# One batch's first queries, keys and values issued in place of empty steps, one batch part earlier

## The chip, the cores and the metric

The kernel runs on one core of a Trainium2 chip. The metric is the device time of one execution in microseconds (us). Engines are named as in the profile: PE (TensorE, matrix products), DVE (VectorE), ACT (ScalarE), POOL (GpSimd, which issues the gathers) and SP (SyncE, which issues the other transfers).

## The reference, cut to what matters

Two layers on x of shape (8, 256, 64, 64), float32. Layer 0 is a group norm, a 1x1 product to queries, keys and values, a 3x3 neighbourhood attention mixed with a dynamic 3x3 kernel, a 1x1 projection and the residual. Layer 1 is a group norm and a deformable 3x3 convolution: offsets and masks come from a 3x3 convolution, each tap is a bilinear sample at a computed place.

```python
# layer 0
x = x + _L0_conv_ref(_gn(x), w_qkv, w_kg, b_kg, alpha, beta, w_proj)
#   qkv = einsum('oc,bchw->bohw', w_qkv, x); logits of q with 9 shifted k; softmax
#   out = alpha * conv_out + beta * attn_out, then einsum with w_proj
# layer 1
x = x + _L1_conv_ref(_gn(x), w_off, b_off, w)
#   om = conv3x3(x, w_off) + b_off      (18 offsets and 9 masks for each place)
#   v = bilinear sample of x at 9 places, times sigmoid(mask)
#   einsum('bckhw,ock->bohw', v, w)
```

## The kernel before

**Tiling.** A batch is 8 chunks of 512 places (8 image rows); channels are two halves of 128 partitions. For each chunk the front part of a batch does: `xn` (ACT writes the normalised chunk into XN), eight `qkv` steps (PE; ACT copies each out of PSUM one step later, into QB, KP and VP), scores `s`, `ext`, `lg.out`, `lt`, softmax `soft.*`, the placings `sel` and the products `pv`, and the projection `proj`. After the last chunk comes the norm (`n.aggr` to `n.fin`: short steps that hand over between DVE, PE and ACT). Then, for each chunk, the offsets: `pd` (ACT writes the normalised, padded rows into a place of KP), `tp` (PE transposes them, ACT copies them out, SP stores them as a table in HBM), `om` (PE, three steps), `om.out`, `ot`, and the weights `w.*` on DVE.

**The convolution** of a batch goes over 144 pairs of gathered samples: POOL gathers into ten places G, `scale` multiplies a quarter of a sample by its weight (on ACT while layer 0 of the next batch is issued, on DVE while its offsets are), `lerp` (DVE, L1418 and L1425) adds the other three into V (six places, two to a pair), and `turn` does PE's contraction (L792) of an earlier unit, PE's transposes (L999) of this pair, and ACT's copy into VT (L1153). DVE adds the finished chunk to R (L1209).

**The order of work** is one list, made by `order_of_steps`, which every engine follows in its own queue. While the convolution of batch b is issued, the front part of batch b+1 is issued between its steps. Each step has a weight; a step without one, the empty step `IDLE` too, counts LEAST = 4. `alternate` takes one step from each of its streams in turn. `hop(n)` is n empty steps. How much of the front part is issued is set by `fill`:

```python
while done < LEAD + n * total // (4 * UNITS) and step < BURST * total // (4 * UNITS):
    s = next(fr, None)
```

LEAD is 30 and 4 * UNITS is 288; `total` is the sum of the weights of the front part of batch 1, 2868 in this kernel. Around pair m the list has `lerp m`, portion 2m+1, `turn m-1`, the gathers, `scale m+2`, portion 2m+2.

**What the change touches.** The first chunk's `xn` and `qkv` of batch b+1 are a third stream beside the offsets of chunk 6 of batch b. KP has three places: `k_view(g)` and `kv_view(g)` are both KP[g % 3], so keys and padded rows share them by turns, and `pd` of the next chunk stands ahead of `tp` of this one. XN is one place. X[c] holds a chunk of the residual stream.

Of the kernel before, what the change touches and what calls it, by code (L numbers as in the profile page):

```python
# [84 lines left out]


def order_of_steps(NB):


# [108 lines left out]

    def layer0(b):
        for c in range(NCH):  # L200
            if b > 0 and c + 3 < NCH:
                yield ("load_x", b, c + 3)
            now = [mix(b, c)]
            if c + 2 < NCH:
                now.append(qkv(b, c + 2))
            if c + 1 < NCH:
                now.append(scores(b, c + 1) if c + 1 < NCH - 1 else last_scores(b, c + 1))
            if c > 0:
                now.append(project(b, c - 1))
            if b == 0 and c + 1 < NB:  # L210
                now.append(stats1(c + 1))
            yield from alternate(*now)
        if b == 0:
            yield from alternate(hop(LAST), norm(0, 1))
        else:
            yield IDLE
        yield from project(b, NCH - 1)
        yield from norm(1, b)
        if b == 0:
            yield IDLE  # L220

    def offsets(b, c):
        if c + 1 < NCH:
            yield ("pd", b, c + 1)
        yield ("tp", b, c)
        for jj in range(3):
            yield ("om", b, c, jj)
        yield ("om.out", b, c)
        if b + 1 < NB and 1 <= c <= 3:
            yield ("load_x", b + 1, c - 1)  # L230
# [8 lines left out]
    def offset_phase(b):  # L239

        before = iter(())
        yield ("pd", b, 0)
        yield from hop(HOP if b == 0 else NEXT)
        for c in range(NCH):
            beside = [qkv(b + 1, 0)] if c == NCH - 2 and b + 1 < NB else []
            yield from alternate(offsets(b, c), before, *beside)
            before = weights(b, c)
        yield from alternate(before, first_scores(b + 1) if b + 1 < NB else iter(()))
# [205 lines left out]
def build(nc, x, wqk, wv, wn, wkx, bkg, alpha, beta, wproj, woff, boff, wconv,  # L454
# [6 lines left out]
    with ctx:  # L461
# [73 lines left out]
        d_zero = sem("d_zero")  # L535
        d_x = [sem(f"d_x{i}") for i in range(NX)]
        d_st = [sem(f"d_st{i}") for i in range(NST)]
        d_g = [sem(f"d_g{i}") for i in range(NG)]
# [64 lines left out]

        def kv_view(g):
            return KP[g % 3]

# [7 lines left out]
        def need_kv_slot(e, b, c):  # L614

            g = b * NCH + c
            if c >= 3:
                e.wait_ge(*filled(("s", g - 2, EVEN, 3)))
# [5 lines left out]
        def need_pd_slot(e, b, c):  # L624

            g = b * NCH + c
            if c >= 3:
                e.wait_ge(*filled(("om", g - 3)))
            else:
                e.wait_ge(*filled(("s", b * NCH + NCH - 1, EVEN, 3)))  # L630

        def edges_by(b, c):


            return 5 * b + (2, 3, 4, 4, 4, 4, 4, 5)[c]

# [35 lines left out]
        def _(e):  # L672
# [23 lines left out]
            for s in steps:  # L696
# [10 lines left out]
                elif kind == "load_x" and s[1] > 0:  # L707
# [3 lines left out]
                    e.wait_ge(d_s[c], 16 * b)  # L711
                    e.dma_start(X[c][:, :, :], chunk_of(x[b, :, :], c)).then_inc(d_x[c], 16)
                elif kind == "proj.end":
                    b, c = s[1:]
# [63 lines left out]
        def _(e):  # L778
# [17 lines left out]
            for s in steps:  # L796
# [141 lines left out]
                elif kind == "tp":  # L938
# [3 lines left out]
                    e.wait_ge(edge, edges_by(b, c))  # L942
                    flat = kv_view(g)[:, :, :, :].rearrange("p h r w -> p h (r w)")
                    for i, blocks in enumerate(table_blocks(c)):
# [9 lines left out]
                elif kind == "om":  # L954
# [7 lines left out]
                    for n in range(8 * jj, min(8 * jj + 8, 16)):  # L962
# [3 lines left out]
                        mm = e.matmul(BK[banks.place[use]][32 * q:32 * q + 32, :].rearrange("p (r w) -> p r w", w=W),  # L966
                                      s_woff[:, h, tap, :], kv_view(g)[:, h, ky:ky + RO, kx:kx + W], start=(n < 4), stop=False)
                    if jj == 2:

                        for q in range(4):  # L970
                            h, part = divmod(q, 2)
                            r = RO // 2 * part
                            mm = e.matmul(BK[banks.place[use]][32 * q:32 * q + 32, W * r:W * (r + RO // 2)].rearrange("p (r w) -> p r w", w=W),
                                          s_woff[:, h, 8, :], kv_view(g)[:, h, 2 + r:2 + r + RO // 2, 2:2 + W], start=False, stop=True)
                    if jj == 2:
# [33 lines left out]
        def _(e):  # L1009
# [29 lines left out]
            for s in steps:  # L1039
# [6 lines left out]
                elif kind == "xn":  # L1046
                    b, c = s[1:]
                    g = b * NCH + c
                    e.wait_ge(d_x[c], 16 * (b + 1))
                    if c == 0:  # L1050
                        e.wait_ge(nrm, NRM * (1 if b == 0 else 2))
                    if g > 0:
                        e.wait_ge(*filled(("qkv", g - 1, 7)))
                    for h in range(2):
                        a = e.activation(XN[:, h, :], X[c][:, h, :], ACT.Identity, bias=gn1[:, 2, 2 * b + h:2 * b + h + 1],  # L1055
                                         scale=gn1[:, 1, 2 * b + h:2 * b + h + 1])
# [34 lines left out]
                elif kind == "pd":  # L1091
                    b, c = s[1:]
                    g = b * NCH + c
                    gn = gn2[b % 2]
                    PD = kv_view(g)
                    if c == 0:
# [60 lines left out]
        def _(e):  # L1157
# [40 lines left out]
            def add_projection(b, c, oh):  # L1198
                use = ("pj", b * NCH + c, oh)
                e.wait_ge(*filled(use))  # L1200
                e.tensor_tensor(X[c][:, oh, :], BK[banks.place[use]][:, :], X[c][:, oh, :], ALU.add).then_inc(freed(use)[0], 1)

# [8 lines left out]
            for s in steps:  # L1211
# [115 lines left out]
                elif kind == "pd":  # L1327
                    b, c = s[1:]
                    PD = kv_view(b * NCH + c)
                    if c < 3:  # L1330

# [179 lines left out]
```

## Time and profile before

| | |
|---|---|
| time, median of 3 runs | 5222.3 us (5214.76 to 5226.77) |
| the profiled execution, its own time | 5226.31 us |
| its span, first to last instruction | 5224.5 us |
| mean granted clock of TensorE | 0.974 |
| busy share of the span | PE 93%, DVE 84%, ACT 43%, POOL 43% |
| HBM traffic over the span | 277 GB/s |

The span is the profiled execution's own; stretches of it are given in us from its start. Busy shares are means over the whole span and hide that stretches have different limits. A row of the timeline merges instructions of one group that follow each other; in brackets stand the idle time of the engine ahead of it and what ended that.

### The profile page before, as it was taken

Reading aid. Unit: us, or ns where it says so; the run is one execution under the profiler, and the core shown is the slowest. Engines: PE = TensorE matmul, PEld = TensorE weight load, DVE = VectorE, ACT = ScalarE, POOL = GpSimd, SP = SyncE. Lnnn points to the kernel's source line nnn. Section 1 sums busy time; section 2 is a strip of 40 time slices with the busy share of each in tenths; the row PEclk is TensorE's granted clock in tenths of the full one; section 3 lists DMA queues with packets and bytes.
Section 4 is the critical chain, followed back from the end, with each engine's and each line's share of the span. In section 5 each row is a group of like instructions: output and inputs, shape, how many; then the busy total and the mean of one; then the engine's idle time right before and its main releaser. Section 6 shows DMA issues by size and latency. Waiting matters only on the chain. (4 is left out here: it accounts for less than half of the span.)

```text
span 5224.5 us, 79746 instructions
## 1 busy us (share of the span) xinstructions
PE 4864.4 (93%) x26576; PEld 2648.0 (51%) x26576; DVE 4400.1 (84%) x11254; ACT 2232.3 (43%) x5332; POOL 2263.3 (43%) x2311
## 2 busy tenths in 40 slices
PE   7889999999999999999999999999999999998888
PEld 4545554455545555455554555455554455543433
DVE  5748889788897888888898788888888788898888
ACT  2244444344443444434443444434444344443444
POOL 0004444344444444434443444444444344445665
PEclk9989999999999999999999999999999999999899
DMA  5447789778797787978788787887878878798998
GB/s 169 144 145 243 269 278 326 271 262 282 251 348 261 266 278 267 342 246 282 268 287 323 247 281 267 292 309 257 276 262 316 283 267 281 257 324 321 369 378 320
DMA packets 493251, 1451.47 MB, mean 278 GB/s; under 512 B 47525, under 2 KB 117549, under 8 KB 492589
## 3 DMA queue, kind: packets, MB, share of 16 engines
q0 software_dynamic: 331776, 1208.11, 66.6%
q1 hardware_dynamic: 161068, 238.27, 12.8%
q8 instruction: 216, 3.54, 0.3%
q14 instruction: 191, 1.56, 0.1%
HBM read 1309.60 MB, written 136.59 MB: 277 GB/s over the span
## 5 line engine op out<-in xcount | busy, mean ns | idle before, releaser
L773 POOL DMA_INDIRECT G<-table,IDX x2304 | 2262.4, 982 | 2918.1 <-DVE V L1425 2104.9
L792 PE MATMUL ps<-VT,s_wconv 128*128 128x512 f32 x4608 | 2293.3, 622 | 91.8 <-DVE R L1209 50.2
L1425 DVE SCALAR_TENSOR_TENSOR V<-G,WT,V 128x256 f32<-128x256 f32 x4608 | 2021.3, 480 | 123.4 <-DVE V L1425 2.8
L1153 ACT ACTIVATE VT<-ps 128x512 f32<-128x512 f32 x1152 | 686.4, 596 | 2374.2 <-PE ps L999 1994.7
L792 PEld LDWEIGHTS ps<-VT,s_wconv 128*128 128x128 f32 x4608 | 830.9, 195 | 928.8 <-issue 881.6
L1418 DVE SCALAR_TENSOR_TENSOR V<-G,WT 128x256 f32<-128x256 f32 x2304 | 1008.0, 479 | 112.3 <-ACT G L1142 44.0
L999 PEld LDWEIGHTS ps<-s_ident,V 128*128 128x128 f32 x4608 | 579.4, 144 | 734.1 <-issue 731.6
L1173 DVE TENSOR_TENSOR E<-ps,s_band 128x512 f32<-128x512 f32 x1024 | 650.8, 683 | 293.0 <-PE ps L854 159.1
L1142 ACT ACTIVATE G<-G,WT 128x256 f32<-128x256 f32 x1808 | 812.8, 498 | 28.3 <-DMA G<-table,IDX 18.5
L999 PE MATMUL ps<-s_ident,V 128*128 128x128 f32 x4608 | 710.5, 278 | 68.2 <-DVE V L1425 51.1
L830 PE MATMUL ps<-XN,s_wqk 128*128 128x512 f32 x1024 | 494.2, 610 | 31.6 <-ACT XN L1055 30.1
L854 PE MATMUL ps<-QB,KP 64*128 64x256 f32 (+2 forms) x2944 | 301.8, 341 | 0.1
L833 PE MATMUL ps<-s_wv,XN 128*128 128x292 f32 x1024 | 294.0, 417 | 0.0
L854 PEld LDWEIGHTS ps<-QB,KP 64*128 64x128 f32 x2944 | 237.1, 189 | 83.3 <-issue 69.1
L830 PEld LDWEIGHTS ps<-XN,s_wqk 128*128 128x128 f32 x1024 | 177.8, 191 | 197.6 <-issue 159.1
L922 PE MATMUL ps<-E,VP 128*64 128x64 f32 (+2 forms) x3008 | 247.1, 318 | 5.0 <-DVE E L1173 5.0
L935 PE MATMUL ps<-ACX,s_wproj 128*128 128x512 f32 x512 | 244.0, 600 | 0.5 <-ACT ACX L1017 0.5
L966 PE MATMUL ps<-KP,s_woff 128*32 128x512 f32 x2048 | 244.0, 601 | 0.0
L833 PEld LDWEIGHTS ps<-s_wv,XN 128*128 128x128 f32 x1024 | 180.1, 190 | 58.5 <-issue 20.3
L922 PEld LDWEIGHTS ps<-E,VP 128*64 128x64 f32 x3008 | 170.4, 139 | 66.4 <-issue 18.6
L1017 ACT ACTIVATE ACX<-ps 128x168 f32<-128x168 f32 (+1 forms) x384 | 112.2, 402 | 168.3 <-PE ps L922 139.3
L1106 ACT ACTIVATE KP<-X,gn 128x64 f32<-128x64 f32 (+1 forms) x352 | 170.9, 569 | 0.4 <-DVE gn L1270 0.4
(101 smaller groups left out, 2671.9 us busy)
## 6 DMA issues: line engine op xcount, KB each, us to landing
table<-E SPq DMA_DIRECT2D x256, 256.0 KB
G<-table,IDX POOLq DMA_INDIRECT x2304
X<-in_x SPq DMA_DIRECT2D x64, 512.0 KB
x<-X SPq DMA_DIRECT2D x64, 512.0 KB, 5.7
R<-x SPq DMA_DIRECT2D x64, 512.0 KB
out<-R SPq DMA_DIRECT2D x64, 512.0 KB
G<-in_x SPq DMA_DIRECT2D x56, 512.0 KB, 3.9
s_wconv<-in_wconv SPq DMA_DIRECT2D x1, 2304.0 KB, 9.0
```

Of the source, the lines that this page charges most:

```text
L773: e.indirect_dma_start(G[a % NG][:, :], None, T[b % 2], bass.IndirectOffsetOnAxis(ap=IDX[:, col:col + 1], axis=0)).then_inc(d_g[a % NG], 16)
L792: mm = e.matmul(CV[oh][:, :], s_wconv[:, h, t, oh * P:(oh + 1) * P], VT[U % 2][:, h, :], start=(t == 0 and h == 0), stop=(t == 8 and h == 1))
L830: mm = e.matmul(bank[:, :], s_wqk[:, h, n * P:(n + 1) * P], XN[:, h, :], start=(h == 0), stop=(h == 1))
L833: mm = e.matmul(bank[:, 0:C + 36], XN[:, h, (n - 4) * P:(n - 3) * P], s_wv[:, h, :], start=(h == 0), stop=(h == 1))
L854: mm = e.matmul(to, k_view(g + t // 4)[part, hp, P * (t % 4):P * (t % 4) + P], QB[g % 2][part, hp, W * lo:W * hi], start=True, stop=True)
L922: mm = e.matmul(BK[banks.place[use]][64 * (h % 2):64 * (h % 2) + 64, W * lo:W * hi], VP[:, (4 * g + t) % NVT, 64 * h:64 * h + 64], E[prods ...
L999: mm = e.transpose(BK[banks.place[use]][:, 2 * P * h + P * n:2 * P * h + P * n + P], V[(2 * M + n) % NV][:, h * P:(h + 1) * P], s_ident[:, :])
L1142: e.activation(G[a % NG][:, 0:C], G[a % NG][:, 0:C], ACT.Copy, scale=WT[:, col, 0:1]).then_inc(act_scale, 1)
L1153: e.activation(VT[U % 2][:, :, 2 * P * pair:2 * P * (pair + 1)], BK[banks.place[use]][:, :].rearrange("p (h n) -> p h n", h=2), ACT.Copy). ...
L1173: e.tensor_tensor(two_rows(E[prods.place[use[0], use[1], use[3]]][:, :], *to), two_rows(BK[banks.place[use]][:, :], 0, 4, 2), band, ALU.mu ...
L1418: e.scalar_tensor_tensor(vt[:, :], gt[:, C:2 * C], WT[:, col, 1:2], gt[:, 0:C], ALU.mult, ALU.add).then_inc(lerp[0], 1)
L1425: e.scalar_tensor_tensor(vt[:, :], gt[:, q * C:(q + 1) * C], WT[:, col, q:q + 1], vt[:, :], ALU.mult, ALU.add).then_inc(lerp[q - 1], 1)
```

## The change

The chunk-0 stream `qkv(b + 1, 0)` is taken out of the offsets of chunk 6. In `layer0(b)` it stands in place of empty steps: of every second one beside the last mixing (for b > 0), and of every one from the last projection through the norm, as long as the stream has steps. One empty step ahead of the last projection falls away for b > 0. As X[0] then still holds the batch before, the chunk is loaded from HBM straight into XN (`load_xn`, a transfer of its own beside the later load of X[0]) and normalised in place. As a key place of KP is then taken for longer, the padded rows use the two other places by turns (`pd_view`), and `pd` of the next chunk is issued after the first `om` step of this one.

```diff
+def in_place_of(idle, stream, beside, every, to_end=True):
+    n = 0
+    for step in stream:
+        if step == idle:
+            n += 1
+            if n % every == 0:
+                step = next(beside, idle)
+        yield step
+    if to_end:
+        yield from beside
...
     def layer0(b):
+        later = qkv(b + 1, 0) if b + 1 < NB else iter(())
         for c in range(NCH):
             if b > 0 and c + 3 < NCH:
                 yield ("load_x", b, c + 3)
+            if c == NCH - 2 and b + 1 < NB:
+                yield ("load_xn", b + 1)
...
-            yield from alternate(*now)
+            if c < NCH - 1 or b == 0:
+                yield from alternate(*now)
+            else:
+                yield from in_place_of(IDLE, alternate(*now), later, 2, False)
         if b == 0:
             yield from alternate(hop(LAST), norm(0, 1))
-        else:
-            yield IDLE
+        yield from in_place_of(IDLE, ending(b), later, 1)
+
+    def ending(b):
         yield from project(b, NCH - 1)
         yield from norm(1, b)
         if b == 0:
             yield IDLE
 
     def offsets(b, c):
-        if c + 1 < NCH:
-            yield ("pd", b, c + 1)
         yield ("tp", b, c)
         for jj in range(3):
             yield ("om", b, c, jj)
+            if jj == 0 and c + 1 < NCH:
+                yield ("pd", b, c + 1)
...
         for c in range(NCH):
-            beside = [qkv(b + 1, 0)] if c == NCH - 2 and b + 1 < NB else []
-            yield from alternate(offsets(b, c), before, *beside)
+            yield from alternate(offsets(b, c), before)
             before = weights(b, c)
...
+        def pd_view(g):
+            b, c = divmod(g, NCH)
+            return KP[((b + 1) * NCH + 1 + c % 2) % 3]
...
         def need_kv_slot(e, b, c):
-            if c >= 3:
+            if c >= 3 or (b > 0 and c == 0):
                 e.wait_ge(*filled(("s", g - 2, EVEN, 3)))
...
         def need_pd_slot(e, b, c):
-            if c >= 3:
-                e.wait_ge(*filled(("om", g - 3)))
+            if c >= 2:
+                e.wait_ge(*filled(("om", g - 2)))
...
+                elif kind == "load_xn":
+                    b = s[1]
+                    e.wait_ge(*filled(("qkv", b * NCH - 1, 7)))
+                    e.dma_start(XN[:, :, :], chunk_of(x[b, :, :], 0)).then_inc(d_xn, 16)
...
                 elif kind == "xn":
+                    early = b > 0 and c == 0
+                    if early:
+                        e.wait_ge(d_xn, 16 * b)
+                    else:
+                        e.wait_ge(d_x[c], 16 * (b + 1))
+                        if g > 0:
+                            e.wait_ge(*filled(("qkv", g - 1, 7)))
...
-                        a = e.activation(XN[:, h, :], X[c][:, h, :], ACT.Identity, bias=gn1[:, 2, 2 * b + h:2 * b + h + 1],
+                        a = e.activation(XN[:, h, :], XN[:, h, :] if early else X[c][:, h, :], ACT.Identity, bias=gn1[:, 2, 2 * b + h:2 * b + h + 1],
...
                 elif kind == "pd":
-                    PD = kv_view(b * NCH + c)
-                    if c < 3:
+                    PD = pd_view(b * NCH + c)
+                    if c < 2:
                         need_pd_slot(e, b, c)
                         e.memset(PD[:, :, :, 0:EW:EW - 1], 0.0).then_inc(edge, 1)
```

## Rows read from the trace of the kernel before

**Rows 1.** The page, its head and busy time of each engine.

```profile
span 5224.5 us, 79746 instructions
PE 4864.4 (93%) x26576; PEld 2648.0 (51%) x26576; DVE 4400.1 (84%) x11254; ACT 2232.3 (43%) x5332; POOL 2263.3 (43%) x2311
```

**Rows 2.** Windows of batch 1: PE, PEld, DVE, ACT, POOL busy, clock, DMA share, GB/s.

```profile
1405.50:1434.30 28.80, 22.52 (x133) 11.87 (x132) 25.97 (x63) 12.08 (x34) 12.38 (x13) 0.94 0.74 252
...
1411.40:1414.80 3.40, 3.40 (x7) 1.40 (x6) 2.50 (x6) 0.00 (x0) 2.65 (x3) 0.50 1.04 410
...
1434.30:1468.30 34.00, 33.83 (x160) 17.72 (x160) 32.01 (x71) 12.90 (x31) 17.86 (x20) 0.95 0.89 315
1468.30:1479.00 10.70, 7.38 (x28) 3.95 (x28) 9.95 (x32) 7.64 (x16) 5.23 (x6) 1.00 0.98 354
1479.00:1557.10 78.10, 78.09 (x482) 38.76 (x483) 69.72 (x246) 39.03 (x82) 36.17 (x38) 1.00 0.99 364
1557.10:1589.40 32.30, 30.95 (x138) 16.01 (x137) 26.87 (x85) 11.41 (x27) 13.46 (x14) 0.95 0.83 290
```

**Rows 3.** Timeline of PE, batch 1: start, length, idle before.

```profile
1410.72 0.41 PE L903 MATMUL ps<-ACX,s_selp 32*128 32x176 bf16 x6 [2.55 <-ACT ACX L1012]
1411.06 3.45 PE L792 MATMUL ps<-VT,s_wconv 128*128 128x512 f32 x4
...
1439.99 1.88 PE L792 MATMUL ps<-VT,s_wconv 128*128 128x512 f32 x4
1441.71 0.60 PE L999 MATMUL ps<-s_ident,V 128*128 128x128 f32 x4
1442.15 1.88 PE L935 MATMUL ps<-ACX,s_wproj 128*128 128x512 f32 x4
...
1479.01 1.09 PE L951 MATMUL ps<-s_ident,KP 128*128 128x128 f32 x8 [1.40 <-ACT KP L1106]
...
1560.33 2.55 PE L830 MATMUL ps<-XN,s_wqk 128*128 128x512 f32 x4 [1.35 <-ACT XN L1055]
```

**Rows 4.** Timeline of ACT, batch 1, end of the norm, first offsets, chunk 6.

```profile
1473.79 1.28 ACT L1045 ACT_TABLE_LOAD   x1
1475.40 0.20 ACT L1045 ACTIVATE gnt<-gnt 128x2 f32<-128x2 f32 x1 [0.33 <-DVE gnt L1263]
1475.51 0.58 ACT L1153 ACTIVATE VT<-ps 128x512 f32<-128x512 f32 x1
1475.98 0.89 ACT L1142 ACTIVATE G<-G,WT 128x256 f32<-128x256 f32 x2
1476.79 2.17 ACT L1106 ACTIVATE KP<-X,gn 128x512 f32<-128x512 f32 x4
...
1479.34 2.83 ACT L1106 ACTIVATE KP<-X,gn 128x512 f32<-128x512 f32 x6
...
1558.76 1.52 ACT L1055 ACTIVATE XN<-X,gn 128x512 f32<-128x512 f32 x2
```

**Rows 5.** Groups of PE in chunk 6's offsets: busy, mean ns, idle before.

```profile
L830 PE MATMUL ps<-XN,s_wqk 128*128 128x512 f32 x16 | 8.4, 650 | 1.3 <-ACT XN L1055 1.3
L833 PE MATMUL ps<-s_wv,XN 128*128 128x292 f32 x16 | 4.3, 409 | 0.0
```

**Rows 6.** Timeline of DVE, one pair with its scalings in the offsets.

```profile
1582.86 0.60 DVE L1405 TENSOR_SCALAR G<-G,WT 128x256 f32<-128x256 f32 x2
1583.38 0.87 DVE L1418 SCALAR_TENSOR_TENSOR V<-G,WT 128x256 f32<-128x256 f32 x2
1584.17 1.86 DVE L1425 SCALAR_TENSOR_TENSOR V<-G,WT,V 128x256 f32<-128x256 f32 x4
```

**Rows 7.** The page's DMA issues: a load of one chunk, us to landing.

```profile
G<-in_x SPq DMA_DIRECT2D x56, 512.0 KB, 3.9
```

**Rows 8.** Timeline of PE in batch 0's front part, its norm.

```profile
308.23 0.35 PE L808 MATMUL ps<-mv,s_g 128*128 128x2 f32 x2 [2.71 <-DVE mv L1244]
...
313.17 1.97 PE L951 MATMUL ps<-s_ident,KP 128*128 128x128 f32 x8 [3.10 <-ACT KP L1106]
```

More of the change, by code:

```diff
@@ L536, in build @@
         d_x = [sem(f"d_x{i}") for i in range(NX)]
+        d_xn = sem("d_xn")
         d_st = [sem(f"d_st{i}") for i in range(NST)]
@@ L602, in kernels_by @@
             return sum(3 * len(runs(n)) for n in range(g + 1))
-        def kv_view(g):
-            return KP[g % 3]
+        def pd_view(g):
+            b, c = divmod(g, NCH)
+            return KP[((b + 1) * NCH + 1 + c % 2) % 3]
         def k_view(g):
@@ L632, in edges_by @@
         def edges_by(b, c):
-            return 5 * b + (2, 3, 4, 4, 4, 4, 4, 5)[c]
+            return 4 * b + (2, 3, 3, 3, 3, 3, 3, 4)[c]
         def need_rows(e, k, g):
@@ L942, in _ @@
                     e.wait_ge(edge, edges_by(b, c))
-                    flat = kv_view(g)[:, :, :, :].rearrange("p h r w -> p h (r w)")
+                    flat = pd_view(g)[:, :, :, :].rearrange("p h r w -> p h (r w)")
                     for i, blocks in enumerate(table_blocks(c)):
@@ L966, in _ @@
                         mm = e.matmul(BK[banks.place[use]][32 * q:32 * q + 32, :].rearrange("p (r w) -> p r w", w=W),
-                                      s_woff[:, h, tap, :], kv_view(g)[:, h, ky:ky + RO, kx:kx + W], start=(n < 4), stop=False)
+                                      s_woff[:, h, tap, :], pd_view(g)[:, h, ky:ky + RO, kx:kx + W], start=(n < 4), stop=False)
                     if jj == 2:
@@ L973, in _ @@
                             mm = e.matmul(BK[banks.place[use]][32 * q:32 * q + 32, W * r:W * (r + RO // 2)].rearrange("p (r w) -> p r w", w=W),
-                                          s_woff[:, h, 8, :], kv_view(g)[:, h, 2 + r:2 + r + RO // 2, 2:2 + W], start=False, stop=True)
+                                          s_woff[:, h, 8, :], pd_view(g)[:, h, 2 + r:2 + r + RO // 2, 2:2 + W], start=False, stop=True)
                     if jj == 2:
@@ L1048, in _ @@
                     g = b * NCH + c
-                    e.wait_ge(d_x[c], 16 * (b + 1))
+                    early = b > 0 and c == 0
[5 more added lines that the diff above has]
+                            e.wait_ge(*filled(("qkv", g - 1, 7)))
                     if c == 0:
                         e.wait_ge(nrm, NRM * (1 if b == 0 else 2))
-                    if g > 0:
-                        e.wait_ge(*filled(("qkv", g - 1, 7)))
                     for h in range(2):
-                        a = e.activation(XN[:, h, :], X[c][:, h, :], ACT.Identity, bias=gn1[:, 2, 2 * b + h:2 * b + h + 1],
+                        a = e.activation(XN[:, h, :], XN[:, h, :] if early else X[c][:, h, :], ACT.Identity, bias=gn1[:, 2, 2 * b + h:2 * b + h + 1],
                                          scale=gn1[:, 1, 2 * b + h:2 * b + h + 1])
@@ L1094, in _ @@
                     gn = gn2[b % 2]
-                    PD = kv_view(g)
+                    PD = pd_view(g)
                     if c == 0:
@@ L1200, in add_projection @@
                 e.wait_ge(*filled(use))
+                if c == 0 and b > 0 and oh == 0:
+                    e.wait_ge(d_x[c], 16 * (b + 1))
                 e.tensor_tensor(X[c][:, oh, :], BK[banks.place[use]][:, :], X[c][:, oh, :], ALU.add).then_inc(freed(use)[0], 1)
```

## The prediction, made before the kernel was run

> **What bounds the kernel now.** I read the page first, then one batch cut into stretches, then the order of work on TensorE and ScalarE inside the stretches that the change touches. The page says that TensorE is busy 93% of the span and VectorE 84% [rows 1]. The busy share alone does not say which of them sets the end, so look at the stretches of one batch [rows 2]: here the convolution of batch 1 runs beside the front part (layer 0 and offsets) of batch 2. From the last placings to the last projection (1434.3 to 1468.3) TensorE is busy 33.83 of 34.0 us, and VectorE 32.01: TensorE is full, VectorE nearly. In the norm (1468.3 to 1479.0) TensorE has 3.3 us free and VectorE is full. Through the offsets of chunks 0 to 5 (1479.0 to 1557.1) TensorE is busy 78.09 of 78.1. In the offsets of chunk 6, where the next batch's queries, keys and values stand now (1557.1 to 1589.4), TensorE lacks 1.35 us and VectorE is idle for 5.4. So TensorE's queue sets the time, and its work is the same before and after. What can change the time is (1) pauses of that queue, (2) the half clock that follows some of them, (3) stretches where TensorE is emptied so far that VectorE becomes the bound.
>
> **How a step gets its place.** An empty step has no work, but it has weight 4 in the pacing rule of `order_of_steps`, so convolution work is issued in its time. A step that begins after weights w goes into the first portion n with 30 + n*total//288 > w. Portions 2m+1 and 2m+2 lie around `turn(m-1)`: TensorE's contraction and transposes, ScalarE's copy of them into VT, and then ScalarE's two scalings of G. Two steps in portions 2k and 2k+1 therefore have no convolution work of TensorE between them; steps in 2k+1 and 2k+2 have. The total before is 2868. After it: +4 (`load_xn`), -4 (the lone empty step ahead of the last projection), +56 for ten steps put in, -40 for ten empty ones, -56 taken from the offsets of chunk 6: 2828, so a portion is 9.82 weights and not 9.96.
>
> **The change part by part, for batches 1 to 6.** With every second empty step replaced, the 19 empty steps of the last mixing take `xn` and the eight `qkv` steps; the first empty step of the last projection takes `qkv.end`. The stream is then used up: none of it reaches the norm.
>
> *The moved products.* A `qkv` step is four rows of L830 or of L833. Rows of that shape follow each other at full clock in 1.72 us (a contraction from 1439.99 to the transposes at 1441.71, [rows 3]); the last four steps take about 1.0 each (4.3 us for their 16 rows, [rows 5]). A chunk is 4 x 1.72 + 4 x 1.0 = 10.9 us. It goes from a stretch where TensorE is full into one where TensorE is full. So it costs 10.9 there and gives 10.9 back here: nothing by itself.
>
> *The wait for XN.* Before, TensorE waits 1.35 us for it in chunk 6 [rows 3], and the granted clock of that stretch is 0.95, that is 1.6 us of work lost in 32.3 [rows 2]. Both go. After it, weights 1910 put `xn` into portion 192, right behind `turn(94)`, and 1918 put the first product into 193; no other step of TensorE and no turn lies between. ScalarE begins its copy into VT when TensorE's transposes end, and XN stands behind that copy and two scalings: 0.58 + 0.89 + 1.52 = 3.0 us [rows 4] in which TensorE has nothing to do. Queued behind the waiting product are everything of TensorE, and VectorE's lerps, which need V's buffers back. Below this the pause can go to 0 only if TensorE falls a turn behind ScalarE, which this order does not allow. The pause of 2.55 us at 1410.72 is the same pattern: a step behind VT, scalings and two sets of copies [rows 3]. After it TensorE ran 3.4 us at a granted clock of 0.50, the lower of its two levels (1.2 of 2.4 GHz), and four rows took 3.45 in place of 1.88: 1.7 us lost [rows 2, 3]. Sum: +3.0 +1.7 -1.35 -1.6 = +1.75. Bounds: -3 (no new pause) to +4.7 (the old loss was none on the path).
>
> *The end of the norm.* Before, `pd` of chunk 0 is in portion 211 and its `tp` in 212, with `turn(104)` between: TensorE pauses 1.40 us for KP [rows 3], as ScalarE wrote KP in 2.17 from 1476.79 on [rows 4]. After it, the weights are 16 more (2142 and 2150): both are in portion 216, behind `turn(106)`. From the end of those transposes ScalarE still has VT 0.58, the scalings 0.89 and KP 2.17: 3.6 us. The table load of 1.28 and the root, 0.20 [rows 4], now come just ahead of this VT and make it about 0.8 late: 4.4 us. So +3.0, and such a pause is long enough for the half clock that followed the 2.55, and that did not follow the 1.40 here (the next stretch has 1.00, [rows 2]): +1.7. Sum +4.7; bounds 0 to 6.4. The margin of this place is small, `pd` begins one weight inside portion 216. The Trainium skill (ScalarE: Activation LUTs, What ACT_TABLE_LOAD costs) puts a change of table at about 2.66 us with its drain; by that the pause would be 5.8, and the sum some 10 us larger. The row has 1.28, and the next instruction follows 0.33 later, put down to VectorE. The sum goes by the row.
>
> *A pause that goes.* The step behind the 2.55 us pause moves one portion later, with `turn(89)` now between the copies and it, which covers them. TensorE gets back 2.55 + 1.7, but in that stretch (1405.5 to 1434.3) VectorE is busy 25.97 of 28.8 [rows 2], so it is the next bound, and no more than 2.8 us are to be had. I take -2.0; bounds 0 to -4.25.
>
> *Chunk 6 emptied.* 32.3 - 10.9 - 1.35 - 1.6 and two contractions with transposes of 2.15 (1439.99 to 1442.15, [rows 3]) that come earlier now leave TensorE 14.2 us. VectorE keeps 26.9 less two lerps with scalings (0.60 + 0.87 + 1.86 each, [rows 6]) = 20.2. So VectorE becomes the bound by 6.0 us, less what it has run ahead: V has six places, three pairs, so about two lerps, 6.7. I take +1.0; bounds 0 to 6.
>
> *The rest at nothing.* `pd` of c+1 now stands behind the copies of `tp`: ScalarE's 2.83 us for it [rows 4] have two turns and two `om` steps of TensorE (some 6 us) ahead of the next `tp`; uncovered it would be a pause of about 1 us a chunk. The copies of `tp` come earlier, but nothing waits for them. One memset of 0.1 us less a batch is lost in the noise. `load_xn` adds 512 KB six times on SP's queue; its wait is for products done a chunk before, what follows it on SP (stores and loads of R and X1) is not due for some us, and the DMA share there is 0.74 [rows 2]. Such a load takes 3.9 us to land [rows 7]; uncovered, +23 in all.
>
> *Ends.* Batch 7's front part has no later batch, but the total of 2828 holds for it too; `pd` and `tp` of chunk 0 again fall into one portion (2122 and 2130 into 214): +4.7 - 2.0 = +2.7. In batch 0's front part, ahead of all convolution work, all ten steps fall into the projection and the norm, where TensorE pauses 2.71 and 3.10 us [rows 8]. But the first product waits for XN, which needs the other norm, ahead of the last projection; following the queue, `tp` comes about 9 us later, while 10.9 and the XN pause leave chunk 6 and some half clock goes: -4. Bounds -13 to +3.
>
> **Sum.** A batch: +1.75 +4.7 -2.0 +1.0 = +5.45. Six batches 32.7, +2.7, -4.0: +31 us. The profiled execution took 5226.3 (its span 5224.5 and 1.8 around it), so 5257.7; it lies 4.0 above the median of the runs shown, 5222.3. I forecast 5254.
>
> **The rivals.**
> *VectorE paces the last chunk, and the kernel gets faster.* For it: VectorE is busy 32.0 of 34.0 us in the last placings and full in the norm [rows 2]; if TensorE's 33.83 hides slack in modelled ends, the products fit there free, and chunk 6 gives back VectorE's idle 5.4 us in each of six batches. That is -32 at most, 5190; with a third eaten by the pauses, 5201. Against it: the rows of TensorE follow each other without a gap from 1434 to 1468. It decides from the point where the slack there exceeds 5.5 us a batch. Chance 0.25.
> *The terms cancel, no change.* If `pd` falls one portion earlier than I count (one weight would do), its pause stays at 1.40, and the batch has 5.45 - 4.7 = +0.75: +3 or so, 5226. The same time comes if the pauses are taken back later by VectorE's lead. Chance 0.16.
> *More waits than I count.* ScalarE's eight copies out of PSUM and VectorE as the full bound in chunk 6 (+5 a batch more, and the vanished pause not on the path, +2): 42 more, 5296. Chance 0.07.
> *The change does not do what it says*: it does it in part. The empty steps of the norm itself stay empty for every batch but the first; this is in the sum.
>
> **How the numbers follow.** The forecast has 0.52; its own range is 5238 to 5272, from the bounds of its two pauses (half the half-clock losses away or the drain there). For 8 in 10 the range goes down to the middle of the faster case and up short of the worst one: 5197 to 5280. About 0.2% (10 us) is what a measurement of this kernel can tell from no change. Slower by more: 0.52 + 0.07 less what falls inside: 0.58. Within: 0.17. Faster: 0.25.
>
> **What would show it.** Right: TensorE's first L830 of a batch waits about 3 us for XN just ahead of the last chunk's first placing; the first L951 of a batch waits over 4 us for KP; the granted clock drops behind both; chunk 6's offsets take 20 us or so and VectorE is full there; the pause for the class copies (L903 on ACX) is gone. Wrong: L830 without a wait there, L951 still at 1.4, or the stretch of the last placings not grown by the 10.9 us of products. What would make it wrong most easily is the place of `pd`, by one weight.

## The result, and the profile after

The changed kernel takes 5281.5 us (median of six runs, 5275.5 to 5288.3), the kernel before 5222.6 (six runs beside it). The ratio is 1.0118, 95% interval 1.0105 to 1.0131 (the two medians alone give 1.0113): slower by 59 us, where 31 were forecast. The profiled execution took 5277.0 us, 50.7 more than that of before. The forecast of 5254 was 27.5 us too low, and the range ended at 5280.

The page of the changed kernel: its span, and the busy time of each engine [rows 1].

```profile
span 5275.2 us, 79745 instructions
PE 4855.7 (92%) x26576; PEld 2636.0 (50%) x26576; DVE 4390.5 (83%) x11210; ACT 2258.3 (43%) x5368; POOL 2254.8 (43%) x2311
```

TensorE is busy 9 us less than before and the span is 51 us longer, so the loss is idle time of TensorE. As the norm now comes later, the scalings of 18 of the 1152 pairs also go from VectorE to ScalarE, which fits their busy times. The windows of batch 1, cut at the same events as [rows 2] (ahead of the wait for R, last placings, norm, offsets of chunks 0 to 5, chunk 6):

```profile
1410.00:1439.00 29.00, 21.45 (x175) 11.84 (x173) 27.18 (x66) 11.57 (x31) 13.50 (x14) 1.00 0.79 270
1439.00:1492.40 53.40, 49.08 (x205) 25.55 (x206) 36.17 (x80) 20.95 (x53) 21.38 (x22) 0.94 0.72 239
1492.40:1507.80 15.40, 9.46 (x37) 4.94 (x35) 13.80 (x40) 9.01 (x18) 6.24 (x7) 1.00 0.73 250
1507.80:1590.30 82.50, 80.80 (x482) 39.37 (x483) 67.73 (x239) 37.94 (x78) 33.96 (x36) 0.98 0.93 340
1590.30:1603.30 13.00, 13.00 (x82) 6.31 (x81) 12.55 (x41) 5.46 (x11) 6.68 (x7) 1.00 0.90 314
```

The last placings went from 34.0 to 53.4 us, the norm from 10.7 to 15.4, the offsets of chunks 0 to 5 from 78.1 to 82.5, and chunk 6 from 32.3 to 13.0. These stretches no longer hold the same number of placings. Between two waits that stand at the same placing in both kernels, the one for R at step 94 of the batch's 144 lerp steps and the one for XN at step 135, there are 178.1 us before and 190.0 after: 11.9 more, where the prediction had 7.5 (its sum of 5.45 without the -2.0 that lies ahead of step 94).

The timeline of TensorE, batch 1, where it waits (start, length, idle before and what ended it):

```profile
1426.91 0.41 PE L931 MATMUL ps<-ACX,s_selp 32*128 32x176 bf16 x6 [1.88 <-DVE E L1206]
1438.98 3.22 PE L820 MATMUL ps<-VT,s_wconv 128*128 128x512 f32 x4 [3.16 <-DVE R L1244]
...
1448.44 2.50 PE L858 MATMUL ps<-XN,s_wqk 128*128 128x512 f32 x4 [2.95 <-ACT XN L1088]
1450.73 3.10 PE L820 MATMUL ps<-VT,s_wconv 128*128 128x512 f32 x4
...
1507.82 1.97 PE L979 MATMUL ps<-s_ident,KP 128*128 128x128 f32 x8 [4.19 <-ACT KP L1139]
...
1605.88 1.96 PE L820 MATMUL ps<-VT,s_wconv 128*128 128x512 f32 x4 [1.51 <-DVE R L1244]
```

The two foreseen pauses are there: 2.95 us for XN (3.0 forecast), with a contraction at half clock behind it (3.10 us for four rows that take 1.88 at full clock, [rows 3]; the granted clock from 1451.0 to 1454.0 is 0.64), and 4.19 us for KP (4.4 forecast, 1.40 in [rows 3]), also with a lower clock behind it (0.67 from 1507.8 to 1513.0; the eight transposes take 1.97 us where they took 1.09). The wait for the class copies, 2.55 in [rows 3], is 1.42 now, but a wait of 1.88 for VectorE's E follows it, and the one for R at step 94 is 3.16 where it was 2.50. In chunk 6, which was to take 20 us or so, VectorE is busy 12.55 of 13.0 us and TensorE all of them, and just behind it TensorE waits for R, that is for VectorE. The sign that the pause for the class copies is gone did not come.

The timeline of ScalarE at the end of the norm, which answers to [rows 4]:

```profile
1502.91 1.28 ACT L1073 ACT_TABLE_LOAD   x1
1504.21 0.20 ACT L1073 ACTIVATE gnt<-gnt 128x2 f32<-128x2 f32 x1
1504.32 0.58 ACT L1186 ACTIVATE VT<-ps 128x512 f32<-128x512 f32 x1
1504.80 0.90 ACT L1175 ACTIVATE G<-G,WT 128x256 f32<-128x256 f32 x2
1505.60 2.17 ACT L1139 ACTIVATE KP<-X,gn 128x512 f32<-128x512 f32 x4
```

The order is the one foreseen: table load and root make the copy into VT late, and KP stands behind copy and scalings. The Trainium skill (ScalarE: Activation LUTs, What ACT_TABLE_LOAD costs) puts a change of table at about 2.66 us, of which the load is about 1.28 and a drain the rest; by that this pause would have been an estimated 5.8 us. The trace agrees with the load (1.28) and not with the sum: the root follows 0.02 us behind it, and the pause is 4.19.

Mean length in us of each stretch of lerp steps, worked out over batches 1 to 5 of each trace (the last four kernels are explained below; every stretch has the same convolution work):

| steps | before | changed | held, stream back | held, stream moved | two in the norm | selections later |
|---|---|---|---|---|---|---|
| 0 to 84 | 356.6 | 351.0 | 355.5 | 357.3 | 355.9 | 355.0 |
| 84 to 96 | 51.6 | 53.8 | 51.6 | 52.6 | 51.1 | 49.3 |
| 96 to 108 | 44.2 | 60.7 | 44.1 | 56.8 | 44.8 | 44.0 |
| 108 to 120 | 54.4 | 58.8 | 57.1 | 57.1 | 56.6 | 56.7 |
| 120 to 132 | 56.5 | 50.2 | 52.0 | 48.3 | 48.5 | 48.5 |
| 132 to 144 | 66.2 | 64.6 | 66.2 | 65.4 | 66.2 | 66.2 |

### The profile page after: what moved, and what is told of

Its sections match the earlier page's. It is cut to its first block and busy times, and to the rows that moved or that the text cites. A ratio compares the mean times of both kernels' runs of the same rounds, so it can differ in the third digit from the quotient of the medians.

```text
span 5275.2 us, 79745 instructions
## 1 busy us (share of the span) xinstructions
PE 4855.7 (92%) x26576; PEld 2636.0 (50%) x26576; DVE 4390.5 (83%) x11210; ACT 2258.3 (43%) x5368; POOL 2254.8 (43%) x2311
## 5 line engine op out<-in xcount | busy, mean ns | idle before, releaser
L1175 ACT ACTIVATE G<-G,WT 128x256 f32<-128x256 f32 x1844 | 831.0, 499 | 40.0 <-DMA G<-table,IDX 28.7
L1236 DVE TENSOR_TENSOR X<-ps,X 128x512 f32<-128x512 f32 x128 | 87.7, 685 | 104.6 <-PE ps L963 94.6
```

The source lines that it names most:

```text
L1175: e.activation(G[a % NG][:, 0:C], G[a % NG][:, 0:C], ACT.Copy, scale=WT[:, col, 0:1]).then_inc(act_scale, 1)
```

## The experiments

The first theory after the result was that pauses opened by the re-dealt places make the loss, so that taking them away one by one gives the time back. Its rivals: the rest of the change costs something; VectorE, not TensorE, decides what the emptied chunk gives back. Ratios are to the kernel before on the same chip. The first four kernels ran on a chip on which the kernel before took 5244.5 us; all others ran where it took 5221 to 5226, and these four were run again there.

**Stream back in chunk 6, the rest of the change kept.**

```diff
-        later = qkv(b + 1, 0) if b + 1 < NB else iter(())
+        later = iter(())
...
+        else:
+            yield IDLE
...
+            beside = [qkv(b + 1, 0)] if c == NCH - 2 and b + 1 < NB else []
-            yield from alternate(offsets(b, c), before)
+            yield from alternate(offsets(b, c), before, *beside)
```

> The stream of the next batch's first queries, keys and values stands in the offsets of chunk 6 again, as before the change, and the lone empty step ahead of the last projection is back. The rest of the change is kept: pd of the next chunk behind the first om step, the offsets' input at two places by turns, and x loaded into XN by a transfer of its own. Theory (what costs is where the stream's steps and the steps behind it fall between the placings): the time of before, 5222 us, give or take 12; the pause for KP at the first tp of a batch is about 1.4 us again. Rival (the reordered pd, the two places or the extra transfer of 512 KB cost something by themselves): 5240 to 5281 us.

Measured: 1.0036 (1.0025 to 1.0047), 5264 us beside 5244.5; 0.36% of 5222 would be 5241, at the rival's lower end. Repeated:

> The kernel with the stream back in chunk 6 and the rest of the change kept, once more on another chip. Theory (re-dealt places cost by themselves: pd of chunk 0 and tp come so that TensorE waits 4.1 us for KP): 1.002 to 1.005. Rival (the first run's 1.0036 was its chip): 0.998 to 1.001.

1.0036 again (1.0022 to 1.0050), 5239.2 us: the moved stream is not all of the loss. The pause for KP is there without it, though a turn stands between pd and tp. ScalarE's and TensorE's timelines of this kernel:

```profile
1480.00 1.28 ACT L1076 ACT_TABLE_LOAD   x1
1481.30 0.20 ACT L1076 ACTIVATE gnt<-gnt 128x2 f32<-128x2 f32 x1
1481.93 2.18 ACT L1142 ACTIVATE KP<-X,gn 128x512 f32<-128x512 f32 x4 [0.43 <-DVE gn L1308]
```

```profile
1484.79 1.94 PE L982 MATMUL ps<-s_ident,KP 128*128 128x128 f32 x8 [4.08 <-ACT KP L1142]
```

In this kernel the root falls one portion later, and KP follows it at once, while in [rows 4] a copy into VT and two scalings stand between them. So the places of pd and tp alone don't tell the pause; that of the root behind its table load counts too.

**xn one turn earlier in the changed kernel.**

```diff
+XN_AT = 20
...
+            if c == NCH - 2 and b > 0 and b + 1 < NB:
+                yield from in_place_of(IDLE, alternate(*now), iter([next(later)]), XN_AT, False)
+                later = chain([IDLE], later)
-            if c < NCH - 1 or b == 0:
+            elif c < NCH - 1 or b == 0:
```

> The changed kernel, with the one step xn of chunk 0 a turn earlier (ahead of the softmax's turn of chunk 7); its old place stays empty and nothing else moves. Theory (a pause of TensorE there is on the path): the pause of 2.95 us for XN and the half clock behind it, about 1.4 us, go in six batches, 26 us less than the changed kernel's 5281, so 5255 us (5245 to 5268). Rival (VectorE paces this stretch, or the products' own 10.9 us cost it): the pause goes from the trace and the time stays at 5275 to 5285 us.

Measured on that first chip: 1.0123 (1.0106 to 1.0140). The changed kernel had not run on that chip, so this alone tells neither gain nor loss; it was repeated with the changed kernel beside it:

> The changed kernel itself, unedited, run beside the kernels with the early xn and the early pd so that all three share a chip. Both theories: 1.0118 of the kernel before, within 0.0015. A ratio above 1.014 would mean that the loss depends on the chip and that the first two comparisons with it were not fair.

> The changed kernel with xn one turn earlier, once more, now beside the changed kernel. Theory (a pause taken away in the last placings comes back as the next wait, since VectorE is nearly full there): within 0.002 of the changed kernel in this call. Rival (the 2.95 us and the half clock are on the path, and the first run hid it by its chip): 0.004 to 0.006 less than the changed kernel in this call.

The changed kernel: 5282.4 us, 1.0117 (1.0100 to 1.0134). With the early xn: 5254.0 us, 1.0060 (1.0043 to 1.0077). That is 28.4 us, 4.7 a batch, which is the price that the prediction gave this pause with its half clock (3.0 and 1.7). In the two traces the six batches are 4.4 us shorter in the mean, 2.9 to 7.2 each, and steps 96 to 108 are 4.0 shorter; the theory of this repetition, that it is worth nothing, fell. The timeline of TensorE has no wait there any more:

```profile
1441.16 0.60 PE L1032 MATMUL ps<-s_ident,V 128*128 128x128 f32 x4
1441.65 1.98 PE L863 MATMUL ps<-XN,s_wqk 128*128 128x512 f32 x4
```

**pd of chunk 0 one step earlier in the changed kernel.**

```diff
-            yield from hop(n)
+            yield from hop(0 if kind == "n.fin" and j == 1 and b > 0 else n)
...
-        yield from hop(HOP if b == 0 else NEXT)
+        yield from hop(HOP if b == 0 else 2 * NEXT)
```

> The changed kernel with pd of chunk 0 one empty step earlier, directly behind the norm's last step, for batches 1 to 7; tp of chunk 0 and all else keep their places, so a turn stands between the two. Theory: the pause for KP of 4.1 us goes to about 1.4 and the half clock behind it (about 1.7 us) goes, 31 us less over seven batches: 5250 us (5240 to 5262). Rival (the pause only covers time that VectorE needs anyway in the norm and the first offsets): 5275 to 5285 us with the pause gone.

1.0159 (1.0142 to 1.0176) on the first chip; repeated beside the changed kernel:

> The changed kernel with pd of chunk 0 one empty step earlier, once more, beside the changed kernel. Theory: pd ahead of the turn makes the queue of ScalarE late for the copy into VT, so nothing is won; within 0.002 of the changed kernel, or up to 0.004 slower as in the first run. Rival: 0.005 to 0.006 less than the changed kernel (pause of 4.1 us on the path).

1.0117 (1.0100 to 1.0134), 5282.5 us: the same as the changed kernel. But the edit did not take the pause away:

```profile
1504.22 1.26 PE L979 MATMUL ps<-s_ident,KP 128*128 128x128 f32 x8 [3.45 <-ACT KP L1139]
```

KP now comes straight behind the root here as well, so the price of this pause was not measured by itself. Nor did all else keep its place: with pd ahead of it, the scaling of one pair a batch goes from ScalarE to VectorE.

**Places held.** A stream step counts with the weight of the empty step that it replaces, load_xn with none, and chunk 6 keeps empty steps of the stream's weight. All other steps are between the same placings as before, except pd of chunks 1 to 7 and, as the change puts them ahead of it, tp, some first om steps and an ot, by one to three portions.

```diff
+    def weigh(s):
+        if s[0] == "load_xn":
+            return 0
+        if s in in_idle:
+            return LEAST
+        return s[1] if len(s) == 2 and s[0] == "idle" else max(WEIGHT.get(s[0], 0), LEAST)
...
+            beside = [spread()] if c == NCH - 2 and b + 1 < NB else []
```

> The changed kernel with every step except the stream's own (and pd of chunks 1 to 7, as the change orders it) at the place between the placings that it had before the change: a stream step counts with the weight of the empty step it replaces, and chunk 6 of the offsets keeps empty steps of the stream's old weight, so that the total is 2868 again. The same products run in the last placings. Here xn has a turn between itself and the first product, and pd of chunk 0 one between itself and tp. Theory (the loss is pauses that the re-dealt places open, not the products): no pause over 1.5 us for XN or KP, none for XN in chunk 6 of the mixing, and 5215 us (5200 to 5235). Rival (TensorE is full in the last placings, so 10.9 us a batch of products cost there, and VectorE keeps chunk 6 from giving them back): 5260 to 5285 us.

1.0112 (1.0095 to 1.0128). Then the same with the stream at its old place (`beside = [qkv(b + 1, 0)]`), which leaves of the change only the order of pd, the two places and the extra load:

> The kernel with the places held and the stream at its old place in chunk 6, so that only the reordered pd, the two places of the offsets' input and the extra transfer into XN are left of the change; every other step stands between the same placings as before. Theory (these parts cost nothing; the 1.0036 with the stream back came from steps that fell between other placings): 0.999 to 1.001. Rival (they cost something by themselves): 1.003 to 1.005.

0.9969 (0.9956 to 0.9981): the kept parts are a gain, which neither the theory nor the rival had. This kernel and the one ahead of it differ in the stream's places alone. Both once more, side by side:

> The kernel with the places held and the products in the last placings, once more, beside the same kernel with the stream at its old place. Theory (the move alone costs: TensorE takes the products' 10.9 us where it is full and gets back only VectorE's idle 3.3 us in chunk 6): 6 to 10 us a batch over the other, that is 0.007 to 0.012 over it. Rival (the first run's 1.0112 was its chip, and the move costs nothing): within 0.002 of it.

> The kernel with the places held and the stream at its old place, once more, as the reference of this call. Both theories: 0.997 of the kernel before, within 0.0015.

Moved 1.0110 (1.0093 to 1.0126), back 0.9966 (0.9954 to 0.9979): 5279.6 and 5205.4 us. The move alone costs 74 us, though the held kernel has no wait for XN in its last placings and one of 1.4 us for KP. So a loss of this size does not need those pauses, and the theory that they are the loss fell. It is 12.4 us a batch, more than the 6 to 10 expected. In the table's stretches it is 11.0: 12.7 in steps 96 to 108 and 2.8 ahead of them, which the theory had at nothing, less 4.5 from step 120 on. Windows of batch 3, steps 96 to 108, 108 to 120 and 120 to 132, of the kernel with the stream back:

```profile
2687.50:2731.60 44.10, 40.67 (x215) 21.20 (x217) 41.61 (x104) 23.98 (x52) 22.98 (x24) 1.00 0.91 328
2731.60:2788.80 57.20, 56.45 (x352) 27.31 (x345) 46.95 (x164) 26.88 (x56) 23.58 (x26) 1.00 0.93 346
2788.80:2840.70 51.90, 51.90 (x276) 26.72 (x278) 46.38 (x160) 21.14 (x46) 23.79 (x25) 1.00 0.95 343
```

and of the kernel with the stream moved:

```profile
2730.30:2785.70 55.40, 50.26 (x243) 25.96 (x245) 42.08 (x105) 26.70 (x61) 21.84 (x23) 1.00 0.74 254
2785.70:2842.80 57.10, 56.35 (x351) 27.31 (x344) 46.84 (x164) 26.84 (x55) 23.45 (x26) 1.00 0.93 345
2842.80:2891.30 48.50, 43.74 (x244) 21.98 (x246) 46.38 (x161) 15.99 (x32) 23.27 (x25) 0.93 0.94 342
```

In the last stretch TensorE loses 8.2 us of busy time, but the stretch only 3.4, as VectorE's 46.38 us stay and fill it. In the first stretch TensorE had 3.4 of 44.1 us free and VectorE 2.5; it gets 11.3 us longer, with 9.6 us more of TensorE's work and the rest in pauses. In batch 1, TensorE has two waits there that it does not have with the stream back:

```profile
1472.62 0.41 PE L949 MATMUL ps<-ACX,s_selp 32*128 32x176 bf16 x6 [1.28 <-DVE E L1224]
...
1486.31 2.62 PE L981 MATMUL ps<-ACX,s_wproj 128*128 128x512 f32 x4 [2.67 <-ACT ACX L1063]
```

What TensorE waits for in the emptied chunk, batch 1 of the same kernel:

```profile
1605.57 0.63 PE L1045 MATMUL ps<-s_ident,V 128*128 128x128 f32 x4 [3.11 <-DVE V L1478]
...
1609.27 2.64 PE L838 MATMUL ps<-VT,s_wconv 128*128 128x512 f32 x4 [2.19 <-DVE R L1262]
```

Both waits are for VectorE. VectorE ends the pair at 1605.42, and TensorE takes it at 1605.57.

**The products cut to 32 columns**, in the last placings (held, moved) and in chunk 6 (before). Those queries, keys and values are not computed.

```diff
+                        if b > 0 and c == 0 and n < 4:
+                            mm = e.matmul(bank[:, 0:32], s_wqk[:, h, n * P:(n + 1) * P], XN[:, h, 0:32],
+                                          start=(h == 0), stop=(h == 1))
...
```

> The kernel with the places held (same order, same waits), but with the sixteen products of the next batch's chunk 0 cut to 32 columns each, so that some 10 of their 10.9 us a batch leave the last placings; those queries, keys and values are then not computed, only the time is read. Theory (new: what costs is the 10.9 us themselves, in a stretch where TensorE is full): 1.0112 of the kernel before less 10 to 13 us in six batches, that is 0.996 to 1.000. Rival (TensorE has slack there that its modelled ends hide, and the loss is elsewhere): 1.008 to 1.012.

> The kernel before, with the same sixteen products cut to 32 columns in their old place, the offsets of chunk 6; the queries, keys and values are again not computed. It measures what chunk 6 gives back when the products leave it. Theory (VectorE becomes the bound there, with about 7 us of its idle time to give): 42 us less than the kernel before, 0.992. Rival (TensorE's queue alone sets the time there too): 10 to 12 us a batch, 0.986 to 0.989.

In the last placings 0.9993 (0.9982 to 1.0004), in chunk 6 0.9882 (0.9865 to 0.9898). The first is as the theory had it. The second is the rival's number: 59.4 us less and not 42. By the stretches, steps 120 to 132 fall from 56.5 to 49.1 us while VectorE's idle time there falls from 10.0 to 2.7: that is 7.4 a batch, 44 in six, about the theory's size and its limit. The rest lies elsewhere, where the theory had nothing: the first lerp begins 5.6 us earlier, as batch 0's front part holds the products too, and steps 0 to 12 are 1.4 us shorter. And the cut stream is not free in the last placings: steps 96 to 108 take 49.6 us with it, 5.5 more than with the stream in chunk 6. The window of that stretch and of chunk 6 in batch 3, held and cut:

```profile
2693.30:2743.30 50.00, 44.28 (x240) 24.35 (x242) 41.97 (x105) 26.69 (x61) 22.54 (x24) 1.00 0.83 286
...
2800.40:2848.60 48.20, 44.16 (x250) 22.42 (x249) 46.54 (x161) 15.99 (x32) 22.75 (x24) 0.96 0.95 344
```

TensorE is busy 3.6 us more than the 40.67 of the kernel with the stream back, and the rest is idle time: in batch 1 of this kernel it still waits 1.4 us for E, which VectorE makes, and 1.6 us for ACX, a copy of ScalarE's. ScalarE is 2.7 us more busy in this stretch, but idle for the 4.0 us ahead of that copy, so it is not the stream's copies in its queue that hold it; what does is not shown.

**ScalarE scales G from chunk 6 on** (held, moved), to make VectorE lighter in the emptied chunk.

```diff
+            if c == NCH - 2:
+                offsets_run[0] = False
             beside = [spread()] if c == NCH - 2 and b + 1 < NB else []
```

> The kernel with the places held, but from chunk 6 of the offsets on ScalarE and not VectorE does the first scaling of G: two instructions of 0.3 us a lerp leave VectorE in 18 lerps a batch, and ScalarE gets 0.9 us a lerp. Theory (VectorE keeps the emptied chunk 6 from giving back): 4 to 6 us a batch, 1.0112 falls to 1.004 to 1.007. Rival (the loss is TensorE's alone, in the last placings): 1.010 to 1.012; more than that if ScalarE's queue becomes late.

1.0079 (1.0062 to 1.0096), short of the theory. Steps 120 to 132 and 132 to 144 of batch 3:

```profile
2831.80:2876.20 44.40, 41.02 (x240) 20.69 (x242) 42.56 (x146) 21.54 (x46) 22.77 (x24) 1.00 0.98 359
2876.20:2945.90 69.70, 63.98 (x311) 35.06 (x304) 44.88 (x123) 27.86 (x67) 24.70 (x26) 0.98 0.72 256
```

With 3.8 us less of VectorE the chunk takes 44.4 in place of 48.5: VectorE does hold it. The next stretch gives that back (69.7 against 66.1 us), as TensorE's waits for XN and LS there grow to 2.0 and 2.3 us when scalings stand ahead of those copies on ScalarE.

**Only two products moved, into pauses.** Held, stream back, but xn ahead of the last projection, the first product behind the norm's first step, the second behind pd of chunk 0.

```diff
             yield ("n.aggr", j, b)
-            yield from hop(n)
+            if b > 0:
+                yield early()
+            else:
+                yield from hop(n)
...
         yield ("pd", b, 0)
-        yield from hop(HOP if b == 0 else NEXT)
+        if b == 0:
+            yield from hop(HOP)
+        else:
+            yield early()
```

> The kernel with the places held and the stream at its old place, but with xn in the lone empty step ahead of the last projection, the first product in the empty step behind the norm's first step and the second in the one behind pd of chunk 0, where TensorE waits 1.4 us each for VectorE and ScalarE; a step of its own then empties the second product's bank. The other six products stay in chunk 6, and everything else keeps its place. Theory (chunk 6 gives back no more than VectorE's idle time there, some 3 to 5 us, and only pauses can take products in without cost): 3.4 us of TensorE's work leave chunk 6 and about 2.8 of it fill pauses, so 1 to 3 us a batch under the kernel with the stream back (0.9969): 0.993 to 0.996. Rival (VectorE is full in the norm, with 2.4 us idle in twelve lerps, so products there delay its chain): 0.997 to 1.002.

0.9937 (0.9920 to 0.9955), 5188.6 us, as the theory had it; the kernel with the stream back, 0.9966, ran on another chip. Steps 96 to 108 and 120 to 132 of batch 3:

```profile
2685.60:2730.60 45.00, 44.46 (x231) 22.92 (x233) 41.75 (x105) 25.91 (x60) 23.54 (x25) 1.00 0.91 333
...
2786.90:2835.50 48.60, 48.60 (x268) 25.19 (x270) 46.46 (x161) 18.41 (x38) 23.73 (x25) 1.00 0.95 343
```

The stretch with the norm takes 3.8 us more of TensorE's work and grows by 0.9. Chunk 6 falls to 48.6 us, as far as with all eight products gone: what leaves beyond the second buys nothing there.

**The selections of chunk 6 one step later**, on top of that. All four fall one portion later, and lt of chunk 7 one portion earlier.

```diff
+        held = b > 0 and c == NCH - 2
+        yield from hop(1 if held else 0)
...
-            yield from hop(1 + alone)
+            yield from hop(0 if held and hp == 0 else 1 + alone)
             yield ("pv", b, c, hp)
```

> The kernel with two products in the norm, with the first three selections of chunk 6 of the mixing one step later (a step inserted ahead of them, one taken out ahead of the first pv), so that a turn stands between the class copies and the first selection; nothing else moves. Theory (VectorE has 4 us idle in that stretch of 51 us, and takes them as the next bound): the pause of 2.54 us goes, 1 to 3 us a batch, 0.990 to 0.993. Rival (other waits, for E and R, take its place, as in the changed kernel): 0.9935 to 0.995.

0.9903 (0.9885 to 0.9921), 5171.7 us: the best kernel of the study, though the one that it builds on ran on another chip. The pause behind the class copies is gone and a wait for VectorE's E stands a few us later. Steps 84 to 96 of batch 3, and that wait in batch 1:

```profile
2620.50:2670.00 49.50, 44.05 (x259) 23.44 (x258) 46.86 (x114) 19.25 (x49) 22.31 (x23) 0.97 0.72 243
```

```profile
1403.30 0.41 PE L975 MATMUL ps<-ACX,s_selp 32*128 32x176 bf16 x6
...
1410.40 0.62 PE L975 MATMUL ps<-ACX,s_selp 32*128 32x176 bf16 x6 [3.08 <-DVE E L1252]
```

The stretch falls by 1.8 us in the mean (51.1 to 49.3), while VectorE's idle time in it falls by 1.7, from 4.1 to 2.4.

## Why the prediction was wrong

The direction held, and two foreseen pauses came as sized; the whole did not, 59 us against 31. By its steps:

- *The wait for XN: right.* Pause 2.95 for 3.0, half clock behind it, and 4.7 us a batch when it is taken away.
- *The end of the norm: right in the trace* (4.19 for 4.4). Its price of 4.7 was not measured by itself. The nearest is the kernel with the stream back beside the held one: with a pause of 4.08 in place of 1.40, its steps 96 to 108 are 4.5 us longer, but the twelve behind them 2.3 shorter, and other steps moved too.
- *Chunk 6 emptied: the step that failed.* The sum had 10.9 us given back less 1.0. That 1.0 was TensorE's 14.2 us against VectorE's 20.2, 6.0 over, less 6.7 for "what it has run ahead". Between the two held kernels, steps 120 to 132 give back 3.6 of the 10.9 (from unrounded means), about what VectorE's idle time there falls by (5.6 to 1.9). The cost is 7.3, beyond the upper bound of 6. The lead was not there, and the trace of the kernel before shows it: in these rows of batch 1, VectorE ends a pair at 1554.50, and TensorE takes this pair at 1556.70.

```profile
1552.65 1.85 DVE L1425 SCALAR_TENSOR_TENSOR V<-G,WT,V 128x256 f32<-128x256 f32 x4
```

```profile
1554.98 1.88 PE L792 MATMUL ps<-VT,s_wconv 128*128 128x512 f32 x4
1556.70 0.60 PE L999 MATMUL ps<-s_ident,V 128*128 128x128 f32 x4
```

  VectorE enters chunk 6 with 2.2 us ahead (3.8 and 2.2 at the two pairs before) and not 6.7: the six places of V are a capacity, not a lead. The better cap, "VectorE's idle 5.4", stood in the prediction, but in a rival and not in the sum.
- *A pause that goes: failed in place.* The -2.0 did not come; steps 84 to 96 got 2.3 longer, with waits for E and R in its stead. The size was fair: when the selections alone are moved, at held places, the stretch falls by 1.8 us.
- *Not in the sum: the other places.* With a total of 2828 in place of 2868 most steps fall into other portions. Steps 0 to 84 became 5.7 us shorter. Without the moved stream a re-deal cost 34 us (1.0036 against 0.9966, the pause for KP included); with it, next to nothing (1.0117 against 1.0110, on two chips). Such a sum of small shifts was not foreseen, and no run here explains it step by step: its cause stays open.
- *The rest at nothing: not quite.* At held places the reordered pd, the two places and the load gain 0.3%: steps 120 to 132 get 4.5 us shorter and 108 to 120 only 2.7 longer, which fits tp coming earlier but was not tested; the wait of 1.35 for XN in chunk 6 is gone from the trace.
- *The ends: more was gained than the sum had.* It had -1.3 for them. In the profiled executions the first lerp comes 2.7 us earlier, batch 6 is 3.5 shorter and the last one 3.8: -10.0 (-6.5 in the second trace of the changed kernel).

Put into the prediction's own sum, with chunk 6 taken from the held kernels: 5.45 + 6.3 (chunk 6) + 4.3 (the pause that did not go) - 5.7 (steps 0 to 84) = 10.3 us a batch. Measured over batches 0 to 5, by their first lerps: 10.1. The agreement is bookkeeping, and in part luck: the 6.3 comes from other places than those of the changed kernel, and the price of KP's pause in the 5.45 was only argued.

Of the rivals, VectorE as the pace of the last chunk was half right: it does limit, but what it limits is the time given back, so the kernel gets slower by it and not faster. "More waits than I count", at 0.07 and 5296, was nearest to what happened: of its terms, VectorE as the full bound in chunk 6 (+5) came at +6.3, and the pause that doesn't pay (+2) at +4.3.

## What to carry to other kernels

Work moved off the engine that sets the time gave back here no more than the next engine's idle time in the stretch that it left; read that from the windows first, and read a lead as the time between one engine's end of a piece and the other's start on it, not from the number of buffers. Where the receiving stretch is full, move only as much as its pauses take in: two of eight products, put into waits of 1.4 us, gave all that chunk 6 had to give, and the kernel went from 0.9966 to 0.9937 and not to 1.0110. With an order that is dealt by weights, hold the places of all other steps when one is moved; a change of the total re-deals everything, for 0 to 34 us here.

## What the runs showed of the hardware

One chip ran the kernel before in 5244.5 us, others in 5221 to 5226, and the ratio of the early xn was 1.0123 on the slower one and 1.0060 on another. That does not mean that the early xn is worth less there, as the changed kernel itself did not run on the slower chip. By the traces it is worth about the same in its stretch on both: steps 96 to 108 take 57.5 us with the early xn and 61.7 with the early pd (which keeps the wait for XN) on the slower chip, and 56.3 and 60.6 on the other. The slower chip loses elsewhere: with the early xn, 354.2 against 350.3 us in steps 0 to 84, and 452.1 against 437.4 in the last batch. Why is not known.

And the half clock doesn't follow every pause of one length: behind the wait of 2.54 us for the class copies in batch 1, the next 5 us ran at a granted clock of 1.00 in the repeated kernel with the stream back (first row; the clock stands third from the end) and at 0.66 in the repeated one with the places held and the stream moved (second row).

```profile
1416.10:1421.10 5.00, 5.00 (x33) 2.73 (x34) 4.90 (x11) 1.39 (x3) 3.00 (x4) 1.00 1.02 384
```

```profile
1421.70:1426.70 5.00, 5.00 (x23) 2.48 (x24) 3.34 (x8) 0.55 (x2) 3.00 (x4) 0.66 1.01 356
```
